# Order of score matmuls within an attention step

### Which function is being tuned?

```python
Q = (query @ Wq.T + bq).reshape(B, S, H, Hd).transpose(0, 2, 1, 3)
K = (key @ Wk.T + bk).reshape(B, S, H, Hd).transpose(0, 2, 1, 3)
V = (value @ Wv.T + bv).reshape(B, S, H, Hd).transpose(0, 2, 1, 3)
...
scores = jnp.einsum('bhqd,bhkd->bhqk', Q, K) * scale
attn = jax.nn.softmax(scores, axis=-1)
out = jnp.einsum('bhqk,bhkd->bhqd', attn, V)
out = out.transpose(0, 2, 1, 3).reshape(B, S, D)
return out @ Wo.T + bo
```

### What was edited?

Within a step the second score goes behind the row-maximum pair (and behind the transpose of the maxima, in the last step), and the fourth score goes behind the second row-maximum pair. The other engines' programs are untouched.

```diff
                         before = (y, k - 1) if k else (y - 1, ST - 1)
                         score(y, k, 0)
-                        score(y, k, 1)
                         row_maxima()
                         if k == 3 and y + 1 < NY:
                             transpose_maxima(y + 1)
+                        score(y, k, 1)
                         if before[0] >= 0:
                             value_products(*before, False)
                         score(y, k, 2)
+                        row_maxima()
                         score(y, k, 3)
-                        row_maxima()
                         if before[0] >= 0:
                             value_products(*before, True)
```

### What did one profiled run look like?

One profiled execution on the slowest core, in us unless ns is written; L12 is line 12 of the kernel. 1 busy time (PEld: TensorE's weight loads), 2 busy tenths in 40 slices (PEclk: granted clock), 3 DMA queues, 4 the chain that ended last, 5 costly groups with the idle time before them and its releaser, 6 DMA issues. The chain is left out here.

```text
span 4771.6 us, 57018 instructions
## 1 busy us (share of the span) xinstructions
PE 3852.8 (81%) x19641; PEld 2663.7 (56%) x19641; DVE 2366.4 (50%) x4409; ACT 1717.8 (36%) x2746; POOL 911.3 (19%) x888
## 2 busy tenths in 40 slices
PE   6999999962997679049779999999807999999990
PEld 3444444421786557048555555555706888888880
DVE  4666666557334568457656666666112222222223
ACT  3444444421334669721133433333202233332220
POOL 1111111110000000000033343333052222222115
PEclk8999999985998789579878999999558999999995
DMA  3333333223333442554523333333302112222218
GB/s 113 84 95 97 96 98 98 80 89 108 115 122 121 160 144 102 178 176 156 166 71 86 103 102 98 100 99 89 103 8 107 45 65 81 81 81 81 79 25 292
DMA packets 231667, 500.31 MB, mean 105 GB/s; under 512 B 44320, under 2 KB 58864, under 8 KB 226096
## 3 DMA queue, kind: packets, MB, share of 16 engines
q1 hardware_dynamic: 217504, 458.74, 30.4%
q0 software_dynamic: 13968, 39.11, 2.4%
HBM read 268.46 MB, written 128.03 MB: 83 GB/s over the span
## 5 line engine op out<-in xcount | busy, mean ns | idle before, releaser
L383 ACT ACTIVATE a_probs<-a_pst 128x512 f32<-128x512 f32 (+3 forms) x1024 | 464.4, 504 | 1023.9 <-PE a_pst L860 534.4
L611 DVE TENSOR_REDUCE a_negmax<-a_pa 128x2 f32<-128x1024 f32 x256 | 313.7, 1225 | 345.7 <-PE a_pa L843 344.8
L860 PE MATMUL a_pst<-a_q_stack,a_k_stack 97*128 97x512 f32 (+3 forms) x1024 | 376.1, 430 | 8.5 <-DMA a_q_stack<-a_negmax_t 7.6
L608 DVE CUSTOM_DVE_ANT_0 a_pa<-a_pa,a_mask_row 128x384 f32<-128x384 f32 (+2 forms) x512 | 225.4, 482 | 295.2 <-PE a_pa L843 295.1
L2156 PE MATMUL e_ph<-e_xt_hi,e_w_hi 128*128 128x320 f32 x1024 | 317.2, 310 | 14.7 <-POOL e_w_lo L2057 14.7
L860 PEld LDWEIGHTS a_pst<-a_q_stack,a_k_stack 97*128 97x128 f32 x1024 | 188.0, 197 | 247.3 <-ACT a_probs L383 185.0
L2122 DVE TENSOR_TENSOR e_g_lo<-e_g,e_g_hi 128x640 fp32r<-128x640 f32 x128 | 149.2, 1175 | 343.3 <-ACT e_g_hi L2089 343.3
L2156 PE MATMUL e_ph<-e_xt_lo,e_w_hi 128*128 128x320 f32 x1024 | 317.0, 310 | 0.0
L2156 PE MATMUL e_ph<-e_xt_hi,e_w_lo 128*128 128x320 f32 x1024 | 316.9, 309 | 0.0
L1682 PE MATMUL md_pd<-m_up_hi,md_p_hi 128*128 128x512 f32 x384 | 150.8, 393 | 177.8 <-DVE md_p_lo L1632 177.8
L843 PE MATMUL a_pa<-a_qk_hi 32*128 32x512 f32 (+3 forms) x1024 | 235.4, 456 | 61.1 <-DVE a_negmax L608 40.3
(11 more groups left out here) (256 smaller groups left out, 8824.6 us busy)
## 6 DMA issues: line engine op xcount, KB each, us to landing
a_q_stack<-a_qk_hi SPq DMA_DIRECT2D x512, 64.0 KB, 2.0
a_k_stack<-a_qk_hi SPq DMA_DIRECT2D x512, 64.0 KB, 2.0
e_raw<-in_w SPq DMA_DIRECT2D x16, 2048.0 KB, 13.2
gate_raw<-mi_out SPq DMA_DIRECT2D x48, 512.0 KB, 2.7
mi_raw<-gate_raw SPq DMA_DIRECT2D x48, 512.0 KB, 4.4
up_raw<-mi_out SPq DMA_DIRECT2D x48, 512.0 KB, 3.1
mp_raw<-up_raw SPq DMA_DIRECT2D x48, 512.0 KB, 4.2
md_raw<-up_raw SPq DMA_DIRECT2D x48, 512.0 KB, 4.1
```

The costliest lines, as they stand in the source:

```text
L383: act.activation(probs[:, k % 2, j, 0:(q1 - q0) * P], pst[:, n % 2, q0 * P:q1 * P], ACT.Exp, scale=SCALE).then_inc(s_exp, 1)
L608: dve.tensor_tensor_reduce(tile, tile, mask_row[:, PW - (k1 - k0) * P:PW], 1.0, -3.0e38, ALU.add, ALU.max, negmax[:, j + u, q:q + 1]).then ...
L611: dve.tensor_reduce(negmax[:, j:j + 2, q:q + 1], pa[:], AX.X, ALU.max).then_inc(s_max, 1)
L860: mm = pe.matmul(out[:, q0 * P:q1 * P], k_stack[0:NR, y % 2, j, k * P:(k + 1) * P], q_stack[0:NR, y % 2, j, q0 * P:q1 * P], start=True, st ...
```

### What were the times without the change?

| what | before |
|---|---|
| median of 3 runs | 4754.82 us (4752.1 to 4766.4) |
| profiled execution, its own time | 4773.41 us |
| span of the profile | 4771.6 us |
| mean granted TensorE clock | 0.877 |
| TensorE busy, first attention, 60 to 960 us | 871.32 of 900 us, clock 0.99 |
| TensorE busy, masked attention, 2430 to 3340 us | 854.47 of 910 us, clock 0.93 |
| TensorE's idle time before `score_max`, released by VectorE's maxima | 16.0 us (first layer), 40.3 us (masked layer) |
| ScalarE busy in the same two stretches | 380.02 and 347.60 us |
| VectorE busy in the same two stretches | 552.99 and 593.91 us |

### Faster or slower?

New time over old: 1.0114, so slower.

The changed kernel takes 4813.56 us (median of 4 runs, 4801.62 to 4835.47) against 4760.61 us for the kernel before (4 runs, 4752.1 to 4775.34): a ratio of 1.0114, 95% interval 1.0084 to 1.0145. It is slower by about 53 us.

A forecast was written before the change was run, and what follows sets the result against it. Both attention layers were taken as bound by TensorE, almost without a gap. Unmasked 37 us plus masked 60 us make 97; less 20 us of waits taken back, about 75 us more, or 4830 us, range 4775 to 4870.

The forecast's parts named there:

- The main cause: TensorE, both attention layers: four excursions from the full array a step instead of two, 0.20 us (unmasked) or 0.32 (masked) each.
- Unmasked layer: Unmasked attention on TensorE: two further excursions a step at 0.20 us, over 93 steps, add 37 us.
- The round trip of 0.20 us: Row-maximum pair inside a projection: 0.09 us to leave the full array and 0.11 to return.
- Masked layer: Masked attention on TensorE: 0.21 us to leave plus 0.11 to return, twice a step over 93 steps, adds 60 us.
- Give-back: TensorE's 56 us of waits for VectorE's maxima: the slower order gives VectorE time, taking back 20 us.
- The way to the other side: Alternating single matmuls hide excursions, wider third-maximum spacing removes about 30 us of waits: 4725 us; chance of over 0.3% faster 0.09.

### Why was the prediction right, and where its sum was off?

The prediction said 4830 us, 75 us more than before; 4813.56 us were measured, 53 us more.

**The main cause was the one named.** It held that the new order leaves the full array four times in a step instead of twice, and that each further excursion costs TensorE about 0.2 us. Measured: a step of the unmasked layer went from 3.08 to 3.47 us, 0.195 us for each of its two separated pairs of scores, and the layer from 934.4 to 967.2 us. That the excursions are the cause, and not the order, was shown by giving the row-maximum matmuls all 128 rows: then the same reordering leaves the unmasked layer at 936.9 us against 935.8, and the whole kernel at 4738.88 us against 4754.12. Moving only the second or only the fourth score cost 23 and 19 us, so each separation has a price of its own.

**Unmasked layer: 37 us predicted, 32.8 measured.** The round trip of 0.20 us, read from a projection around a row-maximum pair, carried over to the scores. A layer has 93 steps with such pairs: at 0.39 us they make 36.3 us, and TensorE's idle time fell by 3.1 us.

**Masked layer: 60 us predicted, 23.5 measured. This term was mis-sized.** The prediction took the way out of the full array as 0.21 us, the second score's 0.48 us (with its masks, until the pair of maxima) less the first's 0.27, and added 0.11 for the way back: 0.32 us for each separated pair. But the second score was not slow only because of what came behind it. The weight loads of the kernel before show what came ahead:

```profile
3001.30 0.10 PEld L864 LDWEIGHTS a_pst<-a_masks,a_ident_b 128*128 128x128 bf16 x1 [0.21 <-issue]
3001.32 0.10 PEld L866 LDWEIGHTS a_pst<-a_masks,a_ident_b 128*128 128x128 bf16 x1
3001.38 0.19 PEld L860 LDWEIGHTS a_pst<-a_q_stack,a_k_stack 97*128 97x128 f32 x1
```

The second score's load of 0.19 us begins at 3001.38, behind the loads for the masks, and its matmul at 3001.40: the short mask matmuls hide next to nothing of it. Its own mask follows it after 0.27 us, where the first score's mask follows after 0.18. So about 0.09 of the 0.21 us was a load left uncovered, and the old order paid that already. The same places in the changed kernel:

```profile
3037.99 0.34 PE L860 MATMUL a_pst<-a_q_stack,a_k_stack 97*128 97x384 f32 x1
...
3038.38 0.38 PE L843 MATMUL a_pa<-a_qk_hi 32*128 32x256 f32 x2
3038.69 0.45 PE L860 MATMUL a_pst<-a_q_stack,a_k_stack 97*128 97x384 f32 x1
...
3039.20 0.85 PE L883 MATMUL a_po<-a_probs,a_v_sb 128*32 128x384 f32 x8
```

Here the first score takes 0.39 us, 0.12 more than before, for leaving the array; the second, behind the pair of maxima, takes 0.51, only 0.03 more than behind the masks. Together that is 0.15 us for a separated pair where 0.32 was reckoned: 0.09 too much on the way out and 0.08 on the way back, since the second score had an uncovered load in the old order too. Over the layer a step took 0.28 us more in the median, 26 us for 93 steps, and the layer grew by 23.5. With the mask matmuls left out, a pair of 384 columns costs 0.195 us again, the unmasked figure, as it should if the uncovered load is what was counted twice; with 256 columns it costs 0.15, which this does not explain.

**Give-back: 20 us predicted, none seen.** A slower order was to give VectorE time and so shorten TensorE's 56 us of waits for the maxima. Those waits stayed: 16.0 to 16.2 us in the first layer, 40.3 to 40.2 us in the masked one. Of the 56 us, 16.4 (9.3 and 7.1) come ahead of a layer's first score, where the order of the scores cannot reach them. TensorE's idle time in the two layers fell by 3.1 us and rose by 2.4 us. The masked term was too high and the give-back too high as well, so the two errors cancel in part, and that the total came nearer than its terms is luck.

**The way to the other side did not occur.** It had the excursion hidden where single scores and small-tile matmuls take turns, and some 30 us of waits removed by the wider spacing of the third maximum. The excursion was not hidden (0.195 us for each separated pair of the unmasked layer), and the waits stayed.

### What carries over to other kernels?

On an engine that is nearly always busy, the order of its work has a price even where no wait changes: count how often it goes from full-array matmuls to small tiles and back, and keep matmuls of one shape together. Read the price from two places that differ in one neighbour only; where both the neighbour ahead and the one behind differ, as with the two masked scores, the difference holds two costs. Look at the timeline of the weight loads, since a load that starts together with its matmul was not hidden.

### What did the runs show of the hardware?

A weight load of the full array starts under the full-array matmul ahead of it: at 616.38 for a score that starts at 616.61. The Trainium skill's page "TensorE: Matmul & The Clock Gate", section "The mechanism", lists as seen in traces that weight loads overlap matmuls in flight only when their row groups differ, while its opening paragraph also lets a load into a background weight buffer go ahead of them. Here a load over 97 rows overlaps a matmul over 128: this agrees with the paragraph and not with the list, and the measurement decides.

The two matmuls of a row-maximum pair, on different 32 rows, run side by side: in the changed kernel 1024 of them at 462 ns make 473 us, and TensorE was busy with them for 238.8, so the two of a pair coincide. Still a pair gains little by it. Inside a projection a pair took, from its start to the next start, 0.43 us on 32 rows and 0.46 over 128 with 512 columns, but 0.31 and 0.24 with 256. Against the 0.03 us gained stand the excursions: with the maxima over all rows, the new order's step in the unmasked layer took 3.17 us, and 3.47 with them on 32 rows.

With the maxima over all rows, the masked layer was granted a clock of 0.97 in the new order and 0.94 in the old one. Whether this belongs to the closer stream or is chance stays open: it is one traced execution each, of the new order the fastest of nine (4719.58 us), of the old one the second slowest of ten (4768.36 us).
